# A graph layer on one core: additions written over the gathered rows, messages formed one unit later, segment sums three units behind, and the first edge layer on 64 array rows

## What was changed

- `total` writes into `hx`, the SBUF tile that holds the gathered rows, and no longer into PSUM. The PSUM bank is seeded again as soon as its `total` is done; GpSimd waits until `ml` has been formed before it gathers into the tile again.
- The messages of unit u-1 are formed in step u, from `hx`: one ScalarE instruction and one VectorE instruction of 1,024 elements per partition in place of two of 512 each. The VectorE one has both inputs in SBUF.
- The segment sum of unit w-1 is issued in step w+2, and all of the node work moves by two steps (`BACK`); `mhl` has three buffers.
- The attributes of a unit lie as two halves of 256 edges, on partitions 0 to 63 and 64 to 127. The first layer is 12 matmuls on 64 rows of the array with 256 columns each, in place of 4 on 128 rows with 512; the two halves of the edges alternate and go into different PSUM banks. Its products are high-high, low-high and high-low; before, the first matmul held two of them and the second held the third and the bias, the latter through rows of ones.
- The bias of the first layer is given to the ScalarE activation. ScalarE writes both feature halves as fp32 `hf` and rounds the first to `hh` with a further copy in SBUF; `hl` is a subtraction of two SBUF tiles.
- `rhi` and `rlo` have 128 partitions by 256 elements in place of 512 elements, and the load of raw attributes has half the bytes.

```diff
-COUNT = 12
+COUNT = 14
+BACK = 2
...
-        bank = [ctx.enter_context(nc.psum_tensor(f"bank{i}", [P, 512], F32)) for i in range(8)]
+        pair = ctx.enter_context(nc.psum_tensor("pair", [P, 2, 512], F32))
+        bank = [pair[:, 0, :], pair[:, 1, :]]
+        bank += [ctx.enter_context(nc.psum_tensor(f"bank{i}", [P, 512], F32)) for i in range(2, 8)]
...
-        raw = sb("raw", [P, NR, 1024], F32, early)
-        rhi = sb("rhi", [P, NM, 512], F32R, early)
-        rlo = sb("rlo", [P, NM, 512], F32R, early)
+        raw = sb("raw", [P, NR, 512], F32, early)
+        rhi = sb("rhi", [P, NM, 256], F32R, early)
+        rlo = sb("rlo", [P, NM, 256], F32R, early)
 
         def part(u):
-            return raw[:, (u // 2) % NR, 512 * (u % 2):512 * (u % 2) + 512]
+            return raw[:, (u // 2) % NR, 256 * (u % 2):256 * (u % 2) + 256]
...
-            eng.tensor_tensor(rlo[F:P, u % NM, :], part(u)[F:P], rhi[F:P, u % NM, :].bitcast(F32),
+            eng.tensor_tensor(rlo[:, u % NM, :], part(u), rhi[:, u % NM, :].bitcast(F32),
                               ALU.subtract).then_inc(r_rl, 1)
...
-                mhl = sb("mhl", [P, 2, 4, 2, D], F32R, c)
...
-                hf = sb("hf", [P, 2, 512], F32, c)
...
+                def feature(k):
+                    return pair[:, :, D * k:D * k + D]
+
+                def halves(tile):
+                    return tile.rearrange("p (h n) -> p h n", h=2)
...
                     for u in range(UNITS):
-                        if u >= NX and u % NW == 0:
-                            eng.wait_ge(r_t, 2 * (u + NW - 1 - NX) + 2)
+                        if u >= NX:
+                            eng.wait_ge(r_ml, u - NX + 1)
...
                     def hidden_high(u):
                         if u >= 2:
                             eng.wait_ge(r_l2, 2 * (u - 2) + 2)
-                        eng.wait_ge(r_l1, 2 * u + 1)
-                        eng.activation(hh[:, u % 2, :], LA[0][:, :], ACT.Relu).then_inc(r_hh, 1)
-                        eng.wait_ge(r_l1, 2 * u + 2)
-                        eng.activation(hf[:, u % 2, :], LA[1][:, :], ACT.Relu).then_inc(r_hf, 1)
+                        eng.wait_ge(r_l1, u + 1)
+                        for k in range(2):
+                            eng.activation(halves(hf[:, u % 2, k, :]), feature(k), ACT.Relu, bias=b1[:, k:k + 1]).then_inc(r_hf, 1)
+                        eng.wait_ge(r_hf, 2 * u + 1)
+                        eng.copy(hh[:, u % 2, :], hf[:, u % 2, 0, :]).then_inc(r_hh, 1)
 
                     def seed(u):
-                        eng.wait_ge(r_ml, 2 * (u - 2) + 2)
                         for q in range(2):
+                            eng.wait_ge(r_t, 2 * (u - 2) + q + 1)
                             eng.copy(LB[(2 * u + q) % 4][:, :].rearrange("p (j n) -> p j n", j=2),
                                      c2[:, :].rearrange("p (a n) -> p a n", a=1).broadcast_to([P, 2, D])).then_inc(r_sd, 1)
 
-                    def message_high(u, q):
-                        if u >= 2:
-                            eng.wait_ge(r_sg, u - 1)
-                        eng.wait_ge(r_t, 2 * u + q + 1)
-                        eng.activation(mh[:, u % 2, 2 * q:2 * q + 2, :],
-                                       LB[(2 * u + q) % 4][:, :].rearrange("p (j n) -> p j n", j=2),
-                                       ACT.Relu).then_inc(r_mh, 1)
+                    def message_high(u):
+                        if u >= 3:
+                            eng.wait_ge(r_sg, u - 2)
+                        eng.wait_ge(r_t, 2 * u + 2)
+                        eng.activation(mh[:, u % 3, :, :], hx[:, u % NX, :, :], ACT.Relu).then_inc(r_mh, 1)
...
-                    for u in range(UNITS):
-                        t = TILE_AFTER.get(u // GU - 1)
-                        if u % GU == 6 and t is not None:
+                    for u in range(UNITS + BACK):
+                        w = u - BACK
+                        t = TILE_AFTER.get(w // GU - 1)
+                        if w % GU == 6 and t is not None:
                             lift(t)
                         if u + 2 < UNITS:
                             hidden_high(u + 2)
-                        message_high(u, 0)
-                        message_high(u, 1)
-                        if u % GU == 0 and u >= GU:
-                            window_out(u // GU - 1)
-                        if u % GU == 4 and t is not None:
+                        if 1 <= u <= UNITS:
+                            message_high(u - 1)
+                        if w % GU == 0 and w >= GU:
+                            window_out(w // GU - 1)
...
@@ -673,9 +673,8 @@
                         if u >= 2:
                             eng.wait_ge(r_l2, 2 * (u - 2) + 2)
                         eng.wait_ge(r_hh, u + 1)
-                        eng.scalar_tensor_tensor(out=hl[:, u % 2, :], in0=LA[0][:, :], scalar=0.0,
-                                                 in1=hh[:, u % 2, :].bitcast(F32),
-                                                 op0=ALU.max, op1=ALU.subtract).then_inc(r_hl, 1)
+                        eng.tensor_tensor(hl[:, u % 2, :], hf[:, u % 2, 0, :], hh[:, u % 2, :].bitcast(F32),
+                                          ALU.subtract).then_inc(r_hl, 1)
...
@@ -691,21 +690,16 @@
                             t = 4 * u + 2 * q + j
                             eng.wait_ge(r_hx[t % (4 * NX)], 16 * (t // (4 * NX) + 1))
                             b = LB[(2 * u + q) % 4][:, D * j:D * j + D]
-                            last = eng.scalar_tensor_tensor(out=b, in0=b, scalar=gt[:, t:t + 1],
-                                                            in1=hx[:, u % NX, 2 * q + j, :],
+                            x = hx[:, u % NX, 2 * q + j, :]
+                            last = eng.scalar_tensor_tensor(out=x, in0=b, scalar=gt[:, t:t + 1], in1=x,
                                                             op0=ALU.mult, op1=ALU.add)
                         last.then_inc(r_t, 1)
 
                     def message_low(u):
-                        if u >= 2:
-                            eng.wait_ge(r_sg, u - 1)
-                        for q in range(2):
-                            eng.wait_ge(r_mh, 2 * u + q + 1)
-                            eng.scalar_tensor_tensor(out=ml[:, u % 2, 2 * q:2 * q + 2, :],
-                                                     in0=LB[(2 * u + q) % 4][:, :].rearrange("p (j n) -> p j n", j=2),
-                                                     scalar=0.0,
-                                                     in1=mh[:, u % 2, 2 * q:2 * q + 2, :].bitcast(F32),
-                                                     op0=ALU.max, op1=ALU.subtract).then_inc(r_ml, 1)
+                        eng.wait_ge(r_mh, u + 1)
+                        eng.scalar_tensor_tensor(out=ml[:, u % 3, :, :], in0=hx[:, u % NX, :, :], scalar=0.0,
+                                                 in1=mh[:, u % 3, :, :].bitcast(F32),
+                                                 op0=ALU.max, op1=ALU.subtract).then_inc(r_ml, 1)
...
                     hidden_low(0)
                     hidden_low(1)
                     eng.wait_ge(s_sl, 1)
-                    onehot(0)
-                    for u in range(UNITS):
-                        t = TILE_AFTER.get(u // GU - 1)
+                    for u in range(UNITS + BACK):
+                        w = u - BACK
+                        t = TILE_AFTER.get(w // GU - 1)
+                        if w % GU == 5 and t is not None:
+                            norm(t)
+                        if u + 2 < UNITS:
+                            hidden_low(u + 2)
+                        if u < UNITS:
+                            total(u, 0)
+                            total(u, 1)
+                        if w % GU == 4 and t is not None:
+                            stats(t)
                         if u + 3 < UNITS:
                             raw_low(eng, u + 3)
-                        if u + 1 < UNITS:
-                            onehot(u + 1)
-                        if u % GU == 4 and t is not None:
-                            stats(t)
-                        if u % GU == 5 and t is not None:
-                            norm(t)
-                        total(u, 0)
-                        if u % GU == 4 and t is not None:
+                        if w % GU == 4 and t is not None:
                             moments(t)
-                        total(u, 1)
-                        if u + 2 < UNITS:
-                            hidden_low(u + 2)
-                        if u % GU == 0 and u // GU - 2 in TILE_AFTER:
-                            finish(TILE_AFTER[u // GU - 2])
-                        message_low(u)
-                        if u % GU == 0 and u >= GU:
-                            window_join(u // GU - 1)
-                        if u % GU == 4 and t is not None:
+                        if w % GU == 0 and w // GU - 2 in TILE_AFTER:
```

(111 more changed lines are left out.)

## The program it belongs to

```python
h = jnp.maximum(_layernorm(x, axis=-1), 0.0)
...
polarity = jnp.clip(edge_attr[:, 0:1], 0.0, 1.0)
raw = edge_attr[:, 1:]
e = jax.nn.relu(raw @ W_e1.T + b_e1) @ W_e2.T + b_e2
gated = e * (polarity + 0.01)
edge_emb = gated @ W_le.T + b_le
src, dst = (edge_index[0], edge_index[1])
msg = jax.nn.relu(x[src] + edge_emb)
aggr = jax.ops.segment_sum(msg, dst, num_segments=x.shape[0])
h = (x + aggr) @ W_g1.T + b_g1
...
return jax.nn.relu(hn) @ W_g2.T + b_g2
```

## Where the time went without the edit

| | before |
|---|---|
| median of 3 runs | 2211.03 us (2210.75 to 2213.24) |
| the profiled execution: time, span | 2212.91 us, 2211.2 us |
| granted TensorE clock, mean | 0.994 |
| PE busy | 2167.2 us (98%), 12104 instructions |
| PEld busy | 1915.1 us (87%) |
| DVE busy | 2098.4 us (95%), 4152 instructions |
| ACT busy | 1591.3 us (72%), 3112 instructions |
| POOL busy | 1665.4 us (75%), 1679 instructions |
| chain that ended last | PE 95%, DVE 2%, POOL 1%, issue 1%, ACT 1% |
| HBM read, written | 333.82 MB, 12.82 MB |

### Its profile

The page is one execution under the profiler, slowest core; times in us unless marked ns, Lnnn a source line. Parts: engine busy times, 40 slices in busy tenths (PEclk is TensorE's granted clock), DMA queues, the critical chain, the costliest instruction groups (busy, mean ns, idle before and its releaser), DMA issues.

```text
span 2211.2 us, 38948 instructions
## 1 busy us (share of the span) xinstructions
PE 2167.2 (98%) x12104; PEld 1915.1 (87%) x12104; DVE 2098.4 (95%) x4152; ACT 1591.3 (72%) x3112; POOL 1665.4 (75%) x1679
## 2 busy tenths in 40 slices
PE   4999999999999999999999999999999999999997
PEld 3888888888888888888888888888888888888886
DVE  7999999999999999999999999999999999999996
ACT  7677777777777777777777777777777777777774
POOL 6777777777777777777777777777777777777773
PEclk8999999999999999999999999999999999999999
DMA  9555554555555555455555555455545554555552
GB/s 319 167 155 151 157 159 153 159 157 160 156 159 150 158 160 157 151 158 158 156 152 151 163 156 154 150 158 159 156 152 157 160 155 153 157 153 160 154 160 58
DMA packets 136360, 349.31 MB, mean 158 GB/s; under 512 B 32018, under 2 KB 58324, under 8 KB 136148
## 3 DMA queue, kind: packets, MB, share of 16 engines
q0 software_dynamic: 77376, 211.39, 32.6%
q1 hardware_dynamic: 58772, 135.37, 18.6%
HBM read 333.82 MB, written 12.82 MB: 157 GB/s over the span
## 4 chain that ended last, share of the span: by engine, by line
PE 95%; DVE 2%; POOL 1%; issue 1%; ACT 1%; DMA 0%; SPq 0%; DVEq 0%; ACTq 0%
PE bank L856 31%; PE bank L872 17%; PE bank L850 9%; PE bank L852 8%; PE bank L854 8%; PE bank L828 8%; PE bank L829 8%; PE bank L903 2%; PE bank L889 2%; POOL x_sba L374 1%; PE bank L879 1%; PE bank L896 1%; DVE bank L694 0%; ACT ha L353 0%; DVE mhl L704 0%
## 5 line engine op out<-in xcount | busy, mean ns | idle before, releaser
L585 POOL DMA_INDIRECT hx<-gather_table,sidx x1612 | 1626.9, 1009 | 501.0 <-issue 447.7
L856 PE MATMUL bank<-wc,hf 128*128 128x256 f32 x3224 | 958.2, 379 | 0.0
L850 PE MATMUL bank<-wcr,hh 128*128 128x256 f32 x1612 | 706.9, 439 | 0.0
L694 DVE SCALAR_TENSOR_TENSOR bank<-bank,gt,hx 128x256 f32<-128x256 f32 x1612 | 676.4, 483 | 12.7 <-PE bank L856 12.7
L602 ACT COPY bank<-c 128x512 f32<-128x512 f32 x802 | 444.8, 587 | 185.1 <-DVE mhl L704 185.1
L704 DVE SCALAR_TENSOR_TENSOR mhl<-bank,mhl 128x512 fp32r<-128x512 f32 x806 | 517.8, 684 | 24.1 <-ACT mhl L609 18.6
L595 ACT ACTIVATE hh<-bank 128x512 fp32r<-128x512 f32 x403 | 241.1, 598 | 388.2 <-PE bank L829 386.0
L856 PEld LDWEIGHTS bank<-wc,hf 128*128 128x128 f32 x3224 | 492.2, 189 | 0.0
L609 ACT ACTIVATE mhl<-bank 128x512 fp32r<-128x512 f32 x806 | 449.3, 609 | 19.9 <-DVE bank L694 17.3
L852 PE MATMUL bank<-wcr,hh 128*128 128x256 f32 x1612 | 452.4, 281 | 0.0
L854 PE MATMUL bank<-wcr,hl 128*128 128x256 f32 x1612 | 450.7, 280 | 0.0
(11 more groups left out here) (103 smaller groups left out, 1226.0 us busy)
## 6 DMA issues: line engine op xcount, KB each, us to landing
raw<-in_attr_m SPq DMA_DIRECT2D x202, 512.0 KB
hx<-gather_table,sidx POOLq DMA_INDIRECT x1612, 2.9
x_sba<-in_x SPq DMA_DIRECT2D x12, 512.0 KB, 8.8
gather_table<-x_sba SPq DMA_DIRECT2D x12, 512.0 KB, 7.8
xt<-in_x SPq DMA_DIRECT2D x48, 128.0 KB, 4.0
out<-xt SPq DMA_DIRECT2D x48, 128.0 KB
dst_i<-in_dst_m SPq DMA_DIRECT2D x1, 805.5 KB
sidx<-in_src_m SPq DMA_DIRECT2D x1, 805.5 KB
```

Of the source, the lines that this page charges most:

```text
L585: eng.indirect_dma_start(out=hx[:, u % NX, j, :], out_offset=None, in_=tables, in_offset=bass.IndirectOffsetOnAxis(ap=sidx[:, t:t + 1], ax ...
L694: last = eng.scalar_tensor_tensor(out=b, in0=b, scalar=gt[:, t:t + 1], in1=hx[:, u % NX, 2 * q + j, :], op0=ALU.mult, op1=ALU.add)
L850: eng.matmul(o, hh[:, u % 2, e0:e0 + P], wcr[:, 0, :], start=False, stop=False, skip_group_check=seeded)
L856: last = eng.matmul(o, hf[:, u % 2, e0:e0 + P], wc[:, 1, :], start=False, stop=(j == 1), skip_group_check=seeded)
```

## Measured

The kernel now needs 13.5% more time.

The kernel after takes 2511.46 us (median of 8 runs, 2506.48 to 2518.27) against 2212.69 us (8 runs) measured beside it: a ratio of 1.1353, 95% interval 1.134 to 1.1367. It is slower by 299 us, 0.74 us for each of the 403 units. The profiled execution took 2509.89 us with a span of 2508.2 us at a granted TensorE clock of 0.993, against 0.994 before, so the clock is no part of it.

A forecast was written before the change was run, and what follows sets the result against it. TensorE was taken to bound the loop at 5.29 us per unit; its 0.15 us gain gives 5.14 us, but GpSimd ends it at 5.16 us. So 0.13 us x 403 units = 52 us are saved: 2160 us, range 2115 to 2290.

The forecast's parts named there:

- the longer distances only remove waits: Later messages, segment sums and node work: the prediction expected fewer waits from them and gave this no size in microseconds.
- The prediction's step: First layer on TensorE: 4 x 0.235 = 0.94 us per unit becomes 6 x 0.115 = 0.69 us if row halves overlap.
- the change of mode: TensorE entering and leaving the matmuls on 64 rows: 0.1 us per unit allowed.
- the prediction's term: TensorE's pace: the first layer saves 0.15 us per unit, from 5.29 us to 5.14 us.
- fixed floor of 5.16 us: GpSimd's gathers with their issue: 5.16 us per unit, unchanged by the diff, which ends the gain there.
- VectorE's work: VectorE loses work: `rlo` from 0.69 to 0.42 us, the message's low part from 2 x 0.684 to about 1.23 us.
- The strongest rival named: Message's low part on VectorE at half rate: 1.1 us more, about 5.7 us per unit, 2380 us; slower overall 0.26.
- The other rival: First layer on TensorE without overlap of row halves: 12 x 0.115 us, ending near 2390 us; slower overall 0.26.

## Afterwards

### Why the prediction was wrong

It forecast 2160 us, faster, with a range of 2115 to 2290 us. The kernel took 2511 us.

**The main cause: a ring of waits.** The prediction said that the longer distances only remove waits, and gave new waits no term in its sum. But the diff also puts VectorE's `rlo` of unit u+3, the low part of the attributes that the next first layer needs, behind `hl` of unit u+2 and the four additions, all in one step. `hl`, the low part of the hidden features, needs their rounded part `hh`, which needs the whole first layer of u+2. So the first layer of one unit had to wait for that of the unit before it, through ScalarE and VectorE: 5.60 us from one first layer to the next in the shortest turns, where the kernel before took 4.99 us, and the kernel with the narrow first layer alone 5.17 us. With two of the four gathers of each unit left out the kernel after still took 2447.95 us, 5.88 us per unit against 5.29 us before, so this pace is the ring's and not the gathers'. With only the `rlo` instruction moved back to the head of the step the kernel after fell from 2511 to 2391 us, and its shortest turns to 5.17 us. The loss is more than that of the two parts of the change, the narrow first layer and the additions over the gathered rows with the later messages: alone they cost 64 and 85 us, together 299 us. That the ring is what needs both is the likely reading; with the second part alone the matmuls of the first layer waited only 10.4 us of 1000 us for `rlo`, with both 59.4 us.

**The first layer's cost was mis-sized.** The prediction's step was 0.94 us down to 0.69 us and 0.1 us for the change of mode. The two halves do overlap, at 0.12 us per pair of matmuls. But with the first layer alone changed, TensorE was busy without a gap and took 1.11 us for it against 0.93 us: entering and leaving cost 0.4 us, not 0.1 us, since the first narrow weights came 0.52 us after the start of the last wide matmuls ahead of them (1003.89 against 1003.37), where the kernel before had them after 0.22 us, and the wide ones that followed came 0.22 us after the last narrow pair, which alone takes 0.12 us. That kernel took 2277.4 us where 2150 us would have been TensorE's pace by the prediction's term. The Trainium skill, TensorEngine Tiling (Array Packing), Key Properties, says that changing the tiling mode drains the engine; by that rule, the trace agrees that a switch isn't free, at about 0.2 us each.

**GpSimd was taken as a fixed floor of 5.16 us.** Its occupied time rose to 6.02 us per unit with the same instructions. A gather that starts while VectorE works on instructions with two SBUF inputs ends about 0.82 us after the last of them: in 600 us of the kernel after all 154 gathers of 1.00 us or more did, of 398. The change raised such work from 1.39 us per unit (`rlo`, the one-hot) to 3.01 us (`hl`, `rlo`, the message, the one-hot). Moving one operand of the kernel before from PSUM into SBUF, all lengths and waits equal, cost 83 us. In the kernel after, an equally long instruction with one SBUF input in the message's place gave back 64 us, down to the ring's pace. The Trainium skill, SBUF — State Buffer, Who interferes with whom, states that VectorE and GpSimd share a port pair. The same page of the Trainium skill, under A bandwidth-pool intuition that's wrong (but worth ruling out), tells of a DMA of GpSimd's beside a VectorE copy that was blocked until the copy's end; the trace agrees on the blocking, here for gathers beside instructions with two SBUF inputs. That the excess in the kernel before, 0.07 us per gather, had this cause could have been read from its timeline.

**VectorE's work was sized right.** The message instruction took 1.215 us (forecast 1.23), `rlo` 0.415 us (0.42). It bought nothing, because VectorE's total work wasn't the limit: it was busy for 76% of the span. The strongest rival named, a half rate for the SCALAR_TENSOR_TENSOR with two SBUF inputs, didn't occur: 1,024 elements took 1.215 us, which is 0.53 us for 512 elements more than the one-hot's 0.687 us, about 1.03 ns each, as between the instructions of 512 and 256 elements (0.687 and 0.418 us). The prediction had quoted the Trainium skill, Vector Engine (DVE) Microarchitecture Reference, Points that are easy to get wrong, for this half rate; the trace doesn't agree with that sentence, and the measurement decides. The other rival, halves that don't overlap, didn't occur either.

The sum, as differences of medians: 64 us from the narrow first layer (2213 to 2277 us), a further 171 us from the ring and all else of the change while gathers don't limit (to 2448 us, with two of four gathers left out), 63 us from the gathers on top (to 2511 us). The shortest turns give nearly the same for the second term: 5.60 - 5.17 = 0.43 us, times 403 units 173 us. With the ring broken and all gathers in, 114 us stay between 2277 and 2391 us. How they divide between held gathers and TensorE's waits for node work is open.

### What to carry to other kernels

When instructions are reordered, follow each input of the limiting engine's next block back through all engines and count how many units it takes to come round to the same block: a chain that comes round in one unit must be shorter than one unit, and here moving one 0.4 us instruction behind 2.2 us of others (`hl` and the four additions) made such a chain. A full engine at the head of the chain of waits may be full because it is held up; take away half of its work and see whether the time follows. Count an engine's instructions by where their inputs lie, and not only by their length, if another engine can be held up by it: here 83 us for one operand.

### What the hardware showed that was not expected

- A gather of GpSimd took 0.94 us alone and up to 2.9 us when VectorE worked from two SBUF inputs; with instructions back to back it waited for all of them (2.09 us beside the message's low part and then the one-hot). A gather under way doesn't hold up VectorE: the `hl` at 1007.10 in the kernel after started inside a gather and took its usual 0.69 us.
- A VectorE instruction as long as the message's, but with one SBUF input (a reduction, 1.208 us), held no gather up: none of the 127 long gathers of that kernel ended after one.
- Two matmuls on 64 rows each go in 0.12 us together, but each switch between 128 and 64 rows cost about 0.2 us in the middle of a full stream.
